# Attention and two expert layers in one launch: the output projection and norms of a tile run inside the key blocks of the next tile, and TensorE gets unread transposes between its work

## The edit

The output projection of a tile (`project`) now runs on PE inside each key block of the next tile, behind the logits; the norms are split in two (`first_norm`, `second_norm`) and run on DVE inside the key block, between the maxima and the rescaling of `O`, and between the rescaling and the two additions to it. ACT's roots stand inside the block too. They are counted by blocks (`nk`) and not by tiles: a tile with two blocks does them twice. Heads are turned into `pO`, ahead of the router's logits, and null logits go to `pT`, so that neither waits for the norms. The unseen row is made by the same path: `O` starts as the null value in every head, is turned and projected, so L380, L384 and what belonged to them are gone. The row is copied into `unseen` before it is written to the table, and only the write of the next row waits for it.

Besides, `busy(n)` puts n transposes of the identity on PE, whose result nobody reads: 5 for each tile of keys and values, 10 before the first heads are turned, in a tile 8 behind q, 8, 4 and 10 in `after`, in a block 6 before the last `weigh`; 26 at the start of the expert stage, 34 at the start of the dense stage, 30 and 24 at its end.

```diff
 def tile(b, qt, n):                    # keys_values_pe
     pe.wait_ge(xn_row, n + 1)
     ...
+    for _ in range(5):
+        pe.transpose(pT[:, 1, 0:P], ident[:], ident[:])
     pe.wait_ge(xn_col, 2 * n + 2)
...
 def queries(b, qt, nq):                # PE
     ...
     ins.then_inc(q_proj, 1)
+    busy(8)
     pe.wait_ge(q_ready, nq * 2 + 2)
-    pe.wait_ge(f_step, nq * FSTEP + 1)
     for c in range(FC):
-        ins = pe.matmul(pO[:, 0, 2 * c:2 * c + 2], qT[:, c], nk2[:], start=True, stop=True)
+        ins = pe.matmul(pT[:, 0, 2 * c:2 * c + 2], qT[:, c], nk2[:], start=True, stop=True)
...
 def keys(b, qt, kt, nq, nk):           # PE, behind the logits
+    pe.wait_ge(k_done, done(nk * 2))
+    project(nq)
     ...
     def weigh(g):
+        if g == 0:
+            pe.wait_ge(f_step, nk * FSTEP + 1)
         ...
     for g in range(1, 4):
         turn(g)
         weigh(g - 1)
+    busy(6)
     weigh(3)
...
 def after(b, qt, nq, nk):              # PE
     pe.wait_ge(sc_ready, done(nk * 4 + 4))
-    turn_row(nq)
+    busy(8)
+    turn_row(nk)
+    busy(4)
     turn_heads(nq + 1)
     route(nq)
-    project(nq + 1)
+    busy(10)
     turn_logits(nq)
-tiles = pe.snap(live_tiles(pe, "pe_att", queries, keys, after))
-turn_row(tiles)
+busy(10)
+turn_heads(0)
+blocks = pe.alloc_register("pe_blocks")
+tiles = pe.snap(live_tiles(pe, "pe_att", queries, keys, after, blocks))
+project(tiles)
+turn_row(done(pe.snap(blocks)))
...
 def queries(b, qt, nq):                # ACT
-    root(nq, 9)
     act.wait_ge(q_proj, nq + 1)
     ...
-    root(nq, 22)
-    dead_rows_out(nq)
...
     act.activation(st[:, ALPHA], st[:, DIF], ACT.Exp).then_inc(alpha_ready, 1)
+    root(nk, 9)
     keep(3)
+    root(nk, 22)
...
 def queries(b, qt, nq):                # DVE
+    dve.memset(st[:, LEN], 1.0).then_inc(q_step, 1)
     dve.wait_ge(ot_done, nq * 2 + 2)
-    dve.memset(st[:, LEN], 1.0).then_inc(q_step, 1)
     dve.tensor_copy(O[:], repeat(nv[:], H)).then_inc(q_step, 1)
-    norms(nq, nq + 1)
...
     put(17, dve.tensor_copy(st[:, MAX], st[:, TMAX]))
+    first_norm(nk)
     ...
     put(20, dve.tensor_tensor(st[:, LEN], st[:, LEN], st[:, RS], ALU.add))
+    second_norm(nk, nq)
     for half in range(2):
...
-    dve.wait_ge(dead_kept, 2)
-    dve.wait_ge(dead_rows, 16)
+    dve.wait_ge(dead_kept, 3)
...
+for _ in range(26):                    # expert stage
+    pe.transpose(pX[:, 0:P], ident[:], ident[:])
 turn(0)
...
+busy(34)                               # dense stage, start
 pe.wait_ge(f_in, 48)
...
 pe.wait_ge(hid_ready, LAST + 1)        # dense stage, end
+busy(30)
 turn(pe, pU[:], 0)
+busy(24)
```

More of the change, by code:

```diff
@@ L230, in _, with live_tiles @@
                 dve.wait_ge(mask_step, 5)
-        def live_tiles(eng, name, on_tile, on_keys=None, after=None):
-            nq, nk = eng.alloc_register(name + "_nq"), eng.alloc_register(name + "_nk")
+        def live_tiles(eng, name, on_tile, on_keys=None, after=None, blocks=None):
+            nq, nk = eng.alloc_register(name + "_nq"), blocks or eng.alloc_register(name + "_nk")
             eng.reg_mov(nq, 0)
@@ L257, in moe_kernel @@
             xcol = sb("xcol", [P, KD, P], into=ph)
[L258 to L261, removed]
+            nk2_done = sem("nk2_done")
             stats_done, xn_row, xn_t, xn_col, xn_kept, kv_done, kv_kept = [
@@ L376, in keys_values_pe @@
                 pe.wait_ge(att_in, 16 * ATT_LOADS)
[L379 to L385, removed]
                 def tile(b, qt, n):
@@ L407, in _ @@
                     keys_values_sp(sp)
[L409 to L411 removed]
+                    sp.sem_inc(row_out, 16)
                     sp.sem_inc(sc_ready, 5)
@@ L476, in project, with busy @@
                         ins.then_inc(o_proj, 1)
+                    def busy(n):
+                        for _ in range(n):
+                            pe.transpose(pS[:, 3, 0:P], ident[:], ident[:])
                     projected = pe.snap(keys_values_pe(pe))
@@ L553, in columns, with rows_out @@
                         act.activation(col[:].rearrange("p k t -> p (k t)"), pS[:, 0, 0:D], ACT.Copy).then_inc(col_ready, 1)
[L555 to L560, removed]
+                    def rows_out(n):
                         with act.If(n < 1):
-                            act.wait_ge(f_step, FSTEP)
+                            act.activation(unseen[:], row[:], ACT.Copy).then_inc(dead_kept, 1)
+                            act.wait_ge(dead_kept, 1)
                             act.dma_start(table[0:B * N, 0:D].rearrange("(t p) d -> p t d", p=P),
-                                          repeat(row[:], T)).then_inc(dead_rows, 16)
+                                          repeat(unseen[:], T)).then_inc(dead_rows, 16)
+                        with act.If(n > 0):
+                            act.wait_ge(dead_rows, 16)
+                            act.dma_start(table[ds(act.snap(last) * P, P), 0:D], row[:]).then_inc(row_out, 16)
                     def dead_logits(n):
@@ L600, in keys, with heads_high @@
                         act.activation(st[:, ALPHA], st[:, DIF], ACT.Exp).then_inc(alpha_ready, 1)
+                        root(nk, 9)
                         keep(3)
+                        root(nk, 22)
+                    def heads_high(n):
+                        act.wait_ge(ot_done, n * 2 + 2)
+                        act.activation(OT[:, FC // 2:FC].rearrange("p c q -> p (c q)"), pO[:, 1], ACT.Copy).then_inc(ot_high, 1)
                     def after(b, qt, nq, nk):
                         columns(nq)
-                        act.wait_ge(ot_done, nq * 2 + 4)
-                        act.activation(OT[:, FC // 2:FC].rearrange("p c q -> p (c q)"), pT[:, 1], ACT.Copy).then_inc(ot_high, 1)
+                        heads_high(nq + 1)
+                        rows_out(nq)
                         dead_logits(nq)
-                        rows_out(nq, table[ds(act.snap(last) * P, P), 0:D], row[:])
                         act.reg_mov(last, b * QT + qt)
-                    tiles = act.snap(live_tiles(act, "act_att", queries, keys, after))
-                    root(tiles, 9)
-                    root(tiles, 22)
+                    heads_high(0)
+                    blocks = act.alloc_register("act_blocks")
+                    tiles = act.snap(live_tiles(act, "act_att", queries, keys, after, blocks))
+                    root(act.snap(blocks), 9)
+                    root(act.snap(blocks), 22)
                     columns(tiles)
-                    dead_rows_out(tiles)
+                    rows_out(tiles)
                     dead_logits(tiles)
-                    rows_out(tiles, table[ds(act.snap(last) * P, P), 0:D], row[:])
                     act.wait_ge(dead_rows, 16)
@@ L766, in after @@
                         keep(nq)
-                        dve.wait_ge(dead_kept, 2)
-                        dve.wait_ge(dead_rows, 16)
+                        dve.wait_ge(dead_kept, 3)
                         dve.reg_mov(last, b * QT + qt)
-                    tiles = dve.snap(live_tiles(dve, "dve_att", queries, keys, after))
-                    norms(tiles, tiles + 1)
+                    blocks = dve.alloc_register("dve_blocks")
+                    tiles = dve.snap(live_tiles(dve, "dve_att", queries, keys, after, blocks))
+                    first_norm(dve.snap(blocks))
+                    second_norm(dve.snap(blocks), tiles)
                     router(tiles)
                     keep(tiles)
-                    dve.wait_ge(dead_kept, 2)
+                    dve.wait_ge(dead_kept, 3)
         if upto == "att":
@@ L1624, in down, with busy @@
                             ins.then_inc(down_done, 1)
+                    def busy(n):
+                        for _ in range(n):
+                            pe.transpose(pG[:, 0:P], ident[:], ident[:])
+                    busy(34)
                     pe.wait_ge(f_in, 48)
```

42 lines of the change are left out of this document (20 added, 22 removed).

## The program it belongs to

```python
xn  = layernorm(x) * g_in
q   = (xn @ Wq) / 8                       # 16 heads of 64
k,v = xn @ Wkv                            # one key and value head, shared
k,v = concat(null_kv, k), concat(null_kv, v)
sim = q k^T + bias                        # bias: (16, 1024, 1025)
sim = where(causal or key not in mask, -big, sim)
out = softmax(sim) @ v                    # per head
y   = layernorm(out @ Wo) * g_out
z   = expert_choice_ffn(rmsnorm(y) * norm_weight)   # 16 experts, 128 tokens each
x   = x + z
```

## Where the time went without the edit

| | us |
|---|---|
| median of 3 runs | 859.65 |
| lowest, highest | 858.2, 859.97 |
| the profiled execution's own time | 855.36 |
| its span in the trace | 853.6 |
| busy in the span: PE, DVE, POOL, ACT | 681.3, 477.6, 401.6, 341.7 |
| mean granted clock of PE | 0.877 |

### One profiled run, no edit

How to read it: one execution, slowest core, us unless ns; L and a number is a source line. 1 busy time by engine, 2 the same in 40 slices (tenths; PEclk the granted TensorE clock), 3 DMA queues, 4 the chain that set the end, 5 groups by cost and what they waited for, 6 DMA issues and landing times. The chain is left out here.

```text
span 853.6 us, 14267 instructions
## 1 busy us (share of the span) xinstructions
PE 681.3 (80%) x4385; PEld 624.7 (73%) x4386; DVE 477.6 (56%) x1023; ACT 341.7 (40%) x739; POOL 401.6 (47%) x515
## 2 busy tenths in 40 slices
PE   0767777710599999669999998996999999999980
PEld 0666667600499989656888877886899899999980
DVE  3353554368511111163988788974677864676740
ACT  1243435210033323224333343324766665667750
POOL 2132112000144455432565556643687766887883
PEclk9767585555699999869999999997999999999995
DMA  8961490040059998289010102007676564572221
GB/s 235 146 166 39 111 338 0 6 121 4 7 171 322 314 314 231 39 288 332 13 38 26 38 26 76 13 5 238 207 221 200 141 187 87 171 207 40 41 48 21
DMA packets 91760, 111.56 MB, mean 131 GB/s; under 512 B 9632, under 2 KB 80672, under 8 KB 91296
## 3 DMA queue, kind: packets, MB, share of 16 engines
q1 hardware_dynamic: 74032, 89.66, 34.4%
q0 software_dynamic: 11536, 14.30, 9.1%
q10 hardware_dynamic: 6112, 6.61, 2.3%
HBM read 93.84 MB, written 17.32 MB: 130 GB/s over the span
## 5 line engine op out<-in xcount | busy, mean ns | idle before, releaser
L1939 POOL DMA_INDIRECT out<-nyg,si x51 | 82.2, 1611 | 17.9 <-issue 17.9
L1538 POOL TENSOR_TENSOR hidl<-sums,hidh 128x512 fp32r<-128x512 f32 x40 | 52.2, 1305 | 76.4 <-ACT hidh L1726 76.4
L121 POOL TENSOR_TENSOR held<-ones 128x1 f32<-128x1 f32 x137 | 44.8, 327 | 90.1 <-DMA acc<-myg,si 34.2
L1358 POOL DMA_INDIRECT nG<-ytab,gi x54 | 77.4, 1434 | 16.3 <-issue 16.2
L2051 ACT ACTIVATE nh<-npH,c_sb 128x288 f32<-128x288 f32 x128 | 63.5, 501 | 45.4 <-PE npH L1992 44.8
L1851 DVE SCALAR_TENSOR_TENSOR xc<-pY,W,xc 128x264 f32<-128x264 f32 x160 | 67.3, 484 | 0.0
L1611 PE MATMUL pU<-xparts,gparts 128*128 128x512 f32 x240 | 65.3, 408 | 1.3 <-DVE xparts L1782 1.3
L1611 PE MATMUL pG<-xparts,gparts 128*128 128x512 f32 x240 | 63.1, 398 | 1.7 <-ACT sums L1711 1.7
L1104 PEld LDWEIGHTS mpH<-mXT,w_sb 128*128 128x128 f32 x512 | 61.2, 196 | 1.8 <-DVE mXT L1135 1.1
L1104 PE MATMUL mpH<-mXT,w_sb 128*128 128x128 f32 x512 | 61.5, 280 | 0.7 <-DVE mXT L1135 0.7
L1622 PE MATMUL pY<-dparts,hidh 128*128 128x264 f32 x320 | 60.4, 284 | 0.0
(11 more groups left out here) (412 smaller groups left out, 1857.3 us busy)
## 6 DMA issues: line engine op xcount, KB each, us to landing
w_sb<-in_w SPq DMA_DIRECT2D x32, 1024.0 KB, 8.4
w_sb<-in_v SPq DMA_DIRECT2D x30, 1024.0 KB, 8.9
bias_sb<-in_bias SPq DMA_DIRECT2D x4, 1024.0 KB, 14.7
gw<-in_wgate SPq DMA_DIRECT2D x17, 128.0 KB, 2.2
gw<-in_wup SPq DMA_DIRECT2D x17, 128.0 KB, 2.4
acc<-zrow SPq DMA_DIRECT2D x1, 2056.0 KB, 25.6
sums<-acc SPq DMA_DIRECT2D x4, 514.0 KB, 5.7
x_sb<-in_x SPq DMA_DIRECT2D x1, 2048.0 KB, 10.8
```

The costliest lines, as they stand in the source:

```text
L121: pool.tensor_tensor(held[:, n:n + 1], ones[:, 0:1], ones[:, 0:1], ALU.mult)
L1358: pool.indirect_dma_start(G[:, n], None, ytab, bass.IndirectOffsetOnAxis(ap=gi3[:, n:n + 1], axis=0)).then_inc(gathered, 16)
L1538: pool.tensor_tensor(hidl[:, s % 2], hid[:, s % 2], hidh[:, s % 2], ALU.subtract).then_inc(lo_ready, 1)
L1939: pool.indirect_dma_start(result, bass.IndirectOffsetOnAxis(ap=si3[:, n:n + 1], axis=0), yg[:, n], None, bounds_check=B * N - 1, oob_is_er ...
```

## Timing with the edit

The kernel now needs 1.4% less time.

The changed kernel takes 847.15 us, median of 4 runs (845.87 to 848.76), against 858.92 for the kernel before (4 runs of the same series): a ratio of 0.986, 95% interval 0.984 to 0.989, or 11.8 us less. 846.3 was forecast, from a sum of 13.4. The two profiled executions took 855.36 and 846.50 us, 8.9 us apart.

A forecast was written before the change was run, and what follows sets the result against it. No engine is busy throughout the attention; the chain passes from one to the other. Gaps 13.0, blocks -4.6, between blocks 0.6, start 0.5, tail 1.0, later stages 0.8 + 0.4 + 1.7 sum to 13.4: 846.3 us, 8-in-10 range 836 to 861.

The forecast's parts named there:

- Gaps, 14.9 us each: Between tiles, from F (a block's last addition to `O`) to the next first bias addition: 14.9 us against 24.5 and 18.3.
- The stated bound: Sign in the gaps between tiles: null logits should start some 13 us after F, the last addition to `O`, at the latest.
- Blocks, -1.15 us each: In each attention block the second norm stands before both additions to `O`: 1.15 us lost, four times, -4.6 us.
- Between blocks +0.6: Pause between the two blocks of tile 2, 2.85 us before: +2.7 if PE ends early, otherwise 0; taken as +0.6 us.
- tail +1.0: From the attention's last addition to `O` to the stage's end: 20.1 us instead of 21.15, a gain of 1.0 us.
- start +0.5: Start of the attention, up to the first bias addition: between -3 and +1 us, taken as a gain of 0.5 us.
- Later stages, +2.9 us: Unread transposes gain time at the expert stage (0.8), the dense stage's start (0.4) and its end (1.7).
- the +0.4: Dense stage, start: 34 transposes under 6 us of loading, clock likely falling before the first products; gain 0.4 us (0 to 1.4).
- the +1.7: Dense stage, end: 30 transposes hold the clock for 29 matmuls, 24 behind them end late; gain 1.7 us.
- They do not hold or raise the clock: Rival for all unread transposes: dead weight wherever PE is on the path; 7.9 us slower, 867.6 us; chance 0.13.
- Held but not raised: Rival: transposes hold the clock but do not raise it; dense stage's end still gains 1.7; 860.5 us; chance 0.10.
- All at full clock: Rival: full clock throughout, gaps gaining 11.6 + 5.4 us, later stages more; 25.3 us less, 834.3 us; chance 0.16.

## Looking back

### Why the prediction was right, point by point

*Gaps, 14.9 us each.* Measured 15.83, 16.24, 14.41 and 12.67 in two profiles, 14.8 in the mean. The chain was right link by link; which of its links run at half clock differs from run to run. The stated bound, null logits by 13 us after F, held in all four (12.6, 12.2, 11.2 and 9.4).

*Blocks, -1.15 us each.* 17.87, 18.05, 17.84 and 17.18 in the changed kernel make -5.3 against -4.6; the second profile's 17.18, 17.18, 17.17 and 17.63 make -3.5. The step was right in kind: F did not wait for PE, and the norm lay ahead of the additions on DVE. The projection lay where it was meant to (3.72 us at full clock in each of the four blocks) and held the first turn by 0.4 us at most. It missed that POOL's additions for the next block begin as soon as PE is through and slow the row where PE is early (1.05 us in block 0, but 0.48 in the second profile's, where POOL began behind both additions); F came up to 18.05 us after the first addition, not 17.3 to 17.5. For block 0 the prediction's own sum had 17.7 (64.0 less 46.29), so that bound was written too narrow. And its comparison hid the larger price: with the clock up PE could end a block at 14.0 us, as the kernels without the norm in the block show, so where it stands it costs 3 to 4 us.

*Between blocks +0.6, tail +1.0, start +0.5.* 2.4 and 0.5 in the two profiles; 2.2 in both; and 0.0 and 1.0. The start lost 1.34 us at the root to a table load that the prediction had not thought of: what was removed on ACT had also brought the table in early.

*Attention in all.* Foreseen 10.5 (13.4 less 2.9), found 9.7 from the ends of the stage in the first pair of profiles (178.73 and 169.02) and 12.8 as the difference of the means above; single profiles of the changed attention give 10 to 16 against the kernel before.

*Later stages, +2.9 us: the step that failed.* The clock did what was foreseen at two of the three places (1.00 within the first expert's turn, and 1.00 from the end of the dense stage to 576.7 in the changed kernel's first profile), but hardly any time came with it. At the start of the dense stage it had fallen again before the first products, which took 2.93 us as before, so the +0.4 did not come. The expert start gained 0.3 to 0.5 instead of 0.8. At the end of the dense stage the +1.7 cannot be found either. From the turn of the first gathered block to PE's first work on `npZ` in the top-2 stage passed 13.8 us before, 13.5 and 12.1 in the two profiles of the changed kernel, but 12.3 to 13.0 in the four kernels without the later transposes as well: the one profile of the kernel before, with its 29 matmuls at 0.50, was the slowest of all there. And the 24 transposes hold fc1 back: it starts 5.4 us after that turn with them and 4.3 to 4.8 without. Nor does a gain at this place reach the end of the stage. From the first work on `npZ` to the end of the span passed 260.2 us before, 261.4 and 262.2 in the two profiles; from the first instruction of the stage on, 271.1 in the changed kernel's first profile where it had been 270.9, although its first products followed each other by 0.13 us and not by 0.24. In the second profile PE then waits for a gather that POOL issues:

```profile
584.67 0.71 PE L1376 MATMUL npX<-ident,nG 96*128 96x96 f32 x6 [0.80 <-DMA nG<-ytab,gi]
```

The chain that ended last runs through POOL's gathers and scatters and their transfers time and again in this stage. That these bound it is a reading of the traces; no run here changed them. The step that failed is thus twofold: the sum took the clock of one profile at the end of the dense stage for that of every execution, and it let what PE gains at a stage's start pass through to the stage's end.

So the mechanism was right in the attention, where the gain is, and wrong in the later stages. The nearness of the number (847.15 for 846.3) is in part luck. The sum was 13.4 us, the medians moved by 11.8; the kernel before came out at 858.92 in that series and not at 859.65, which hides 0.7 of the difference. On a second chip the same two kernels were 8.4 us apart by the medians (9.7 by the ratio, 0.9887), so the sum was too large by 2 to 5 us, about what the later stages were to bring.

*The rivals.* "They do not hold or raise the clock" is refuted by the 26 (0.50 when they begin, 1.00 when fc1 begins behind them, in eight profiles) and by what the attention's own are worth, 6.5 and 6.3 us. The rule of the Trainium skill that stood beside it (TensorE: Matmul & The Clock Gate, Part 4: PE-mode transpose), that full clock does not engage for transposes, does not hold here, and the run with products shows no gain by theirs. "Held but not raised" falls with the same rows; its 860.5 should have been 860.7 to 861.7 by its own loss of 1 to 2 us. "All at full clock" was half true in the second profile's second gap (12.67 us), never throughout.

### What to carry to other kernels

Where an engine's step is moved, look at what other engines do at its new place, not only at its wait: the same norm took 3.7 us in one place and 7.0 beside POOL's additions. Unread work that keeps PE's clock up paid here where PE is on the chain between two pieces of work, and brought nothing at the starts of the later stages; try it place by place. A gain at the start of a stage counts only if nothing behind it waits for something else. And before a stage is judged from a profile, take a second profile of the same kernel.

### What the runs showed of the hardware

- 26 unread transposes (128x128, fp32), with PE idle ahead of them, raised the clock from 0.50 to 1.00; they themselves took 0.22 us each (5.78 / 26), the price at half clock, so they pay only for what follows. Ten of them at full clock took 1.29 us. The product of the same shape is two instructions and twice the work.
- DVE's 128x256 steps beside POOL's 128x512 additions: 1.17 and 1.37 us instead of 0.41 and 0.43, a step on one column 1.23 instead of 0.15. POOL was slowed as well: its four additions took 6.1 us beside a busy DVE and 4.94 in the run in which they wait for the norm and DVE then mostly waits.
- A table load took 1.28 us and waited with the activation that needs it (21.56, behind the wait for the moments), unless another activation stood ahead of that one's wait (16.79, in the wait).
- The same program showed its clock changes at different places in two executions; the attention differed by 5.9 us between them (152.13 and 146.21), while the two spans were alike (844.7 and 845.3).
